# Probabilities of two units kept, and the sixteen value products of a unit in one burst

### Which function is being tuned?

```python
qkv = q @ in_w.T + qkv_bias                                  # 16 heads of 8
scores = jnp.einsum('bhsd,bhtd->bhst', qh, kh) / scaling     # scaling = 8 ** 0.5
weights = jax.nn.softmax(scores, axis=-1)
out = jnp.einsum('bhst,bhtd->bhsd', weights, vh)
net = out @ out_w.T + out_b
```

### What was edited?

`probs` gets a second buffer, chosen by the parity of the unit. The value products of step 6 of a unit go, and step 2 of the next unit computes all four key tiles, sixteen products in one burst. After the last unit all four are computed behind the steps. An exponential waits for the burst of the unit two before, and the semaphore `pv_done` counts one per unit.

```diff
-        probs = sb("probs", [P, 2, J, S])
+        probs = sb("probs", [P, 2, 2, J, S])
...
-                                     probs[:, kp, j, HALF * i:HALF * (i + 1)], start=(kt == 0), stop=(kt == KT - 1))
-                if i == 1:
+                                     probs[:, u % 2, kp, j, HALF * i:HALF * (i + 1)],
+                                     start=(kt == 0), stop=(kt == KT - 1))
+                if kt == KT - 1:
                     last.then_inc(pv_done, 1)
...
                 if s == 2 and u >= 1:
-                    for kt in (2, 3):
+                    for kt in range(KT):
                         weigh_values(u - 1, kt)
...
-                if s == 6:
-                    for kt in (0, 1):
-                        weigh_values(u, kt)
...
             keep_warm_in(ps_a[:, 2, :], 2)
-            for kt in (2, 3):
+            for kt in range(KT):
                 weigh_values(UNITS - 1, kt)
...
-                if u >= 1:
-
-                    act.wait_ge(pv_done, 2 * (u - 1) + kp + 1)
-                act.activation(probs[:, kp, j, :], ps_b[:, m % BANKS, :], ACT.Exp, scale=SCORE_SCALE
+                if u >= 2:
+                    act.wait_ge(pv_done, u - 1)
+                act.activation(probs[:, u % 2, kp, j, :], ps_b[:, m % BANKS, :], ACT.Exp, scale=SCORE_SCALE
...
-                act.wait_ge(pv_done, 2 * u + 2)
+                act.wait_ge(pv_done, u + 1)
```

### What did one profiled run look like?

The page is one execution under the profiler, slowest core; times in us unless marked ns, Lnnn a source line. Parts: engine busy times, 40 slices in busy tenths (PEclk is TensorE's granted clock), DMA queues, the critical chain, the costliest instruction groups (busy, mean ns, idle before and its releaser), DMA issues.

```text
span 97.5 us, 2248 instructions; the slowest of 8 cores (95.7 to 97.5 us)
## 1 busy us (share of the span) xinstructions
PE 81.7 (84%) x614; PEld 37.8 (39%) x614; DVE 64.1 (66%) x171; ACT 48.9 (50%) x100; POOL 9.2 (9%) x21
## 2 busy tenths in 40 slices
PE   3987999799989989899898998969996898987700
PEld 1363532223444343343443343424632365355500
DVE  4029699799996989989999894640054113825541
ACT  3257681001944778767687777796469211014000
POOL 6200067000000000000000000120000000600030
PEclk9999999999985999999999999999999999999998
DMA  1998588208304031040310000000000000011001
GB/s 23 267 243 226 96 128 121 25 5 108 60 2 54 3 43 19 2 54 0 46 20 2 0 7 5 0 2 0 7 0 0 0 0 0 0 30 33 0 0 54
DMA packets 4843, 4.11 MB, mean 42 GB/s; under 512 B 608, under 2 KB 4320, under 8 KB 4832
## 3 DMA queue, kind: packets, MB, share of 16 engines
q1 hardware_dynamic: 4688, 3.71, 20.7%
q10 hardware_dynamic: 144, 0.26, 1.0%
HBM read 1.97 MB, written 0.26 MB: 23 GB/s over the span
## 4 chain that ended last, share of the span: by engine, by line
PE 70%; ACT 9%; issue 8%; DMA 4%; DVE 3%; POOLq 1%; ACTq 1%; DVEq 0%; POOL 0%
PE ps_o L317 17%; PE ps_b L299 13%; PE ps_a L280 11%; PE ps_b L229 6%; DMA first<-first_in 4%; PE ps_m L334 3%; PE ps_a L372 3%; PE ps_a L364 3%; ACT probs L484 3%; PE ps_o L229 3%; ACT o_raw L491 2%; PE ps_b L364 2%; PE ps_a L246 1%; PE ps_m L327 1%; PE ps_m L259 1%
## 5 line engine op out<-in xcount | busy, mean ns | idle before, releaser
L484 ACT ACTIVATE probs<-ps_b 128x512 f32<-128x512 f32 x64 | 35.7, 604 | 23.9 <-PE ps_b L299 22.9
L572 DVE TENSOR_REDUCE neg_max<-ps_a 128x1 f32<-128x512 f32 x64 | 40.5, 674 | 3.2 <-PE ps_a L280 2.9
L280 PE MATMUL ps_a<-k_stack,q_stack 64*128 64x512 bf16 x64 | 23.5, 396 | 0.7 <-DVE neg_max L572 0.5
L299 PE MATMUL ps_b<-q_stack,k_stack 64*128 64x256 bf16 x128 | 21.6, 280 | 0.6
L317 PE MATMUL ps_o<-probs,v_ones 128*32 128x256 f32 x256 | 17.7, 395 | 0.4 <-ACT probs L484 0.4
L299 PEld LDWEIGHTS ps_b<-q_stack,k_stack 64*128 64x128 bf16 x128 | 7.5, 95 | 13.1 <-issue 11.0
L317 PEld LDWEIGHTS ps_o<-probs,v_ones 128*32 128x32 f32 x256 | 7.0, 110 | 7.0 <-issue 4.5
L280 PEld LDWEIGHTS ps_a<-k_stack,q_stack 64*128 64x128 bf16 x64 | 6.0, 94 | 7.4 <-issue 7.1
L732 POOL TENSOR_TENSOR var_eps<-mean_var,eps 128x2 f32<-128x2 f32 x4 | 0.8, 194 | 74.0 <-DVE mean_var L624 73.9
L229 PE MATMUL ps_b<-warm 128*128 128x512 bf16 x19 | 7.2, 389 | 0.0
L334 PE MATMUL ps_m<-later,o_raw 128*128 128x128 f32 x16 | 3.3, 287 | 4.3 <-ACT o_raw L491 3.7
(11 more groups left out here) (82 smaller groups left out, 74.0 us busy)
## 6 DMA issues: line engine op xcount, KB each, us to landing
q_stack<-q_parts SPq DMA_DIRECT2D x14, 64.0 KB, 2.7
k_stack<-k_parts SPq DMA_DIRECT2D x6, 128.0 KB, 3.6
w_int<-ffn_in SPq DMA_DIRECT2D x1, 576.0 KB, 8.3
pick<-pick_in SPq DMA_DIRECT2D x1, 384.0 KB, 5.2
later<-later_in SPq DMA_DIRECT2D x1, 320.0 KB, 6.4
xT<-xT_in ACTq DMA_DIRECT2D x1, 256.0 KB, 3.7
x_rows<-x_in SPq DMA_DIRECT2D x1, 256.0 KB, 8.6
q_stack<-shift_parts SPq DMA_DIRECT2D x16, 2.0 KB
```

Source lines behind the costliest of these rows:

```text
L280: pe.matmul(ps_a[:, n % BANKS, :], q_stack[rows, half, g, j // 2, P * t:P * (t + 1)], k_stack[rows, p, :], start=True, stop=True).then_inc ...
L299: last = pe.matmul(ps_b[:, m % BANKS, HALF * i:HALF * (i + 1)], k_stack[rows, p, k0:k0 + P], q_stack[rows, half, g, j // 2, :], start=True ...
L484: act.activation(probs[:, kp, j, :], ps_b[:, m % BANKS, :], ACT.Exp, scale=SCORE_SCALE).then_inc(exp_done, 1)
L572: dve.tensor_reduce(neg_max[:, u % 2, j % 2, at:at + 1], ps_a[:, n % BANKS, :], AX.X, ALU.max, negate=True).then_inc(a_reduced, 1)
```

### How fast was the old version?

| | before |
|---|---|
| median of 3 runs | 100.29 us (100.23 to 101.28) |
| the profiled execution's own time | 99.31 us |
| its span, slowest core | 97.5 us |
| busy PE / DVE / ACT | 81.7 / 64.1 / 48.9 us |
| exponential (L484, ACT) | x64, 35.7 us, 604 ns each |
| maxima (L572, DVE) | x64, 40.5 us, 674 ns each |
| value products (L317, PE) | x256, 17.7 us |
| copy to `o_raw` (L491, ACT) | x8, 2.9 us, 368 ns each |

### What was predicted before the run?

No engine alone was taken to bound the kernel; ACT and DVE work between bursts sets the period. Six units add 1.2 to 1.8 us, the tail 0.4 to 0.5, unit 0 returns 0.3: about +1.5, 101.8 us (100.4 to 103.2).

### Did it help?

Run time went up by 8.1%.

The changed kernel takes 107.17 us (median of 8 runs, 106.94 to 107.75) against 99.94 us before (median of 10 runs, 98.63 to 101.28): 7.2 us slower. The ratio is 1.0815, with a 95% interval of 1.074 to 1.089; this ratio, and those given further down, compare fast runs alone, without those in which the cores of one die ran longer at a lower clock, so they differ a little from the quotients of the medians.

What follows compares the result with a forecast made beforehand.

Steps and rivals of the forecast that it cites:

- A unit takes 6.2 to 6.3 us, not 6.03: Mid-kernel: ACT and DVE work between joined bursts sets the period, 0.2 to 0.3 us longer; six units add 1.2 to 1.8 us.
- Unit 0 loses a burst and gives back 0.3 us: First unit: one burst fewer may give back 0.3 us, not more, since DVE with its maxima bounds it.
- Behind the last step 0.4 to 0.5 us are added: Tail: the burst doubles, 1.07 us more, while the last exponential comes up to 0.6 us earlier; 0.4 to 0.5 us added.
- The sum of these terms: Whole kernel: six units, tail and unit 0 together give about +1.5 us, so 101.8 us.
- The way to the other side: Joined bursts: three full tiles carry ACT and DVE through; PE saves some 0.2 us a unit, 99.4 us; no separate chance given.

### Why the kernel became 7.2 us slower and the prediction fell short

The prediction was 101.8 us, within 100.4 to 103.2. The direction was right and the size was not: 107.2 us. The main cause of the measured outcome is that the value products left step 6. There they had been the work that PE did while ACT and DVE used up their tiles; with them gone, PE was busy for 77% of the middle of the kernel and not 91%. That cost time in two ways: every engine waited more, and TensorE's clock fell from 2.4 to 1.2 GHz for stretches of 3.4 or 6.8 us, at moments that differ from core to core. The fastest core of an execution lost 3.55 us, by an estimate (from the first joined burst, below) some 2.3 us of it in waits and 1.2 us in one stretch at half clock. The slowest of the eight, whose time counts, lost 3.65 us more, with further such stretches. With only the second buffer kept and the products back in two bursts the kernel took 99.66 us, so nothing else of the change matters. With the products in two bursts of eight, but in steps 0 and 2 of the next unit, it took 107.5 us; so the length of one burst alone is not the cause either, though that run had a stop of its own ahead of the first burst.

The steps of the prediction, one by one ("joined burst" is all sixteen products of a unit in one go, in step 2 of the next unit):

- *A unit takes 6.2 to 6.3 us, not 6.03, since ACT and DVE owe five tiles each between two joined bursts.* The mechanism is borne out for one of the two kinds of unit, and the size is a little low. The starts of the bursts at full clock were 6.32 and 6.70 us apart, and from the fifth unit on the loss ended. In the unit of 6.32 us ACT began again 0.47 us behind the burst, as forecast, and worked without a wait until 0.84 us into the next one. In the unit of 6.70 us ACT itself waited for PE, for 0.17 and 0.49 us, and why was not tried. By the joined burst of unit 5 an undisturbed core had lost 3.45 us, of which 1.5 came in units 2 to 5, against the 1.2 to 1.8 us that were forecast for six units. A rival, that PE's stop for the transposed outputs in step 0 sets the period, was tested by turning the maxima a step later: the stop left the chain and the starts stayed 6.35 and 6.72 us apart.
- *Unit 0 loses a burst and gives back 0.3 us.* Wrong by 2.2 us. From the first score tile to the end of the first burst of step 2 (step 2 of unit 1) the time grew from 8.35 to 10.27 us. The prediction took DVE as the only bound there, but the burst of step 6 had filled time in which PE waited, and the joined burst put all its length behind the tiles that DVE and ACT needed. In addition, every core of the changed kernel was at half clock for 3.4 or 6.8 us from 28 to 31 us on; before, only one of eight was. On core 3 the burst therefore took 2.60 us, not 1.90. With dummy products in unit 0, and the clock full, the same point came at 9.08 us, so about 1.2 of the 1.9 us are the clock and 0.7 the order of work. With unit 0 alone back in two bursts the kernel took 104.6 us, 2.5 us less.
- *Behind the last step 0.4 to 0.5 us are added.* Measured 0.15 us: from the end of the burst of unit 7 to that of the last one 5.76 us, against 5.61. The last burst began 0.64 us earlier, as the prediction had it (0.6 us). But it took 1.86 us and not twice the 1.07 us of before, so it grew by 0.79 us and not by 1.07.
- *The sum of these terms, all of them at full clock and for one core, is the time.* This is the step that failed most. The prediction had no term for the clock of PE, whose waits it made longer, and none for the slowest of eight cores; it put both at nothing without a reason. The fastest cores lost 3.55 us where 1.5 us were forecast, and the slowest ended at 105.4 us, not at 98.2 us as before. On the slowest one the four gate products took 2.00 us, not 1.06. By the estimate above, the loss at full clock is some 2.3 us, so without the clock the forecast would have been less than 1 us short. That more work on PE keeps the clock up was shown by putting 35 dummy products into its gaps: PE was 84 to 90% busy again, no core fell in mid-kernel, the spans of the traced execution lay within 1.0 us, and the kernel took 104.1 us, 3.0 us less than without the dummies, with 7.5 us of work added (35 times 0.21 us, an estimate from thirteen such products in a row, which took 2.81 us). The opposite case agrees: with the maxima turned so late that PE waited for a transfer in each unit, the clock of a core fell up to seven times and the kernel took 118.1 us.
- *The way to the other side, that ACT and DVE go into a burst with three full tiles and lose nothing.* It did not come about: ACT idled for 1.51 us and DVE for 0.64 us in a joined burst. When the burst at 57.51 us began, ACT had 0.84 us of exponentials left, not three tiles of 0.60 us. The reason is read off the kernel and was not tried: PE itself waits for the same three banks, so when it reaches the burst the other engines have used up part of them. (From 100.29 us this way gives 99.2 us with the prediction's own figures, not 99.4.)

The granted clock in the traces was 1.0 or 0.5, with means between the two only in stretches that hold a fall or a rise, and added work on PE alone kept it at 1.0. The Trainium skill, TensorE: Matmul & The Clock Gate, "What's actually happening", says that "the default state is throttled, and activity releases the throttle", and that the clock has two levels; the traces agree with both. In the 5.2 us ahead of core 0's fall at 51.8 us PE had been busy for 3.46 us, and its longest wait was 0.87 us. The same page of the Trainium skill, under "A second HAM failure mode: psum-queue depth-cycling", tells of a bf16 kernel in which short waits of PE between groups of matmuls, frequent enough, made the clock swing, which agrees.

What stays open: by how much the gap must grow before a core falls, and why at a given point some cores fall and others with the same instructions don't. At 51.4 to 51.9 us three of eight cores fell; the others had the same two waits of 0.85 and 0.86 us in that unit and did not. No experiment went into that.

### What carries over to other kernels?

Work of PE that looks free to move may be what fills its waits. Before moving it, look at PE's busy share of the stretch that it leaves: here it went from 91 to 77%, the clock began to fall in the middle of the kernel, and the falls doubled the loss. On several cores the time is the maximum over them, so a clock that falls now and then on single cores counts on every run: in all twelve executions of the changed kernel the slowest core took 105.2 to 105.9 us, while in eleven of them the fastest took 99.3 to 100.0 us. And before counting on what the other engines have in their banks when a burst starts, read it from the trace: here ACT had 0.84 us of work left, not the 1.8 us of three full banks.

### What did the runs show of the hardware?

Cores with the same instructions differed by 5.9 us in one execution, in steps: the four with one stretch of 3.4 us at half clock ended at 100.0 to 100.2 us, the one with an additional stretch of 3.4 us at 102.4 us, the two with stretches of 6.8 and 3.4 us at 102.9 us, and the one with stretches of 3.4, 3.4 and 6.8 us at 105.9 us. Adding 3.8 us of useless products to PE (an estimate, 18 times 0.21 us) made the undisturbed cores faster (98.7 to 99.7 us against 100.0 to 100.2 us), since it kept the clock up in the first units.
